# Three of the last batch's eight expert products issued ahead of its bias product, in PSUM banks of other stages

### What is the reference?

```python
def _L1_ffn_ref(x, tile_sigs, W, b):
    scores = jnp.einsum('bsd,td->bst', x, jnp.sign(tile_sigs))
    idx = jnp.argmax(scores, axis=-1)
    all_out = jnp.einsum('bsd,tde->bste', x, W) + b[None, None]
    out = jnp.take_along_axis(all_out, idx[:, :, None, None], axis=2)
    return out[:, :, 0, :]
...
x = x + _L1_attn_ref(_layernorm(x, axis=-1), ...)   # a state scan in two directions
x = x + _L1_ffn_ref(_layernorm(x, axis=-1), L1_ffn_tile_sigs, L1_ffn_W, L1_ffn_b)
```

### What was edited?

For the last batch, the first three of eight units (`AHEAD = 3`) are issued on TensorE right behind the logits, before the transpose of the choice and the bias product; the other five keep their place behind the bias. All eight units of that batch are spread over seven banks, 0, 1, 4, 5, 6, 2, 3 and again 0, with waits for the stages that had these banks; only the last unit waits for an addition of the same batch. The other batches are unchanged, and VectorE's order of work is too.

```diff
+AHEAD = 3
+LAST_BANKS = (0, 1, 4, 5, 6, 2, 3, 0)
...
+def y_bank(unit):
+    return unit % 2 if unit < (B - 1) * EX else LAST_BANKS[unit % EX]
+
+
+def y_left_by(unit):
+    if unit < (B - 1) * EX:
+        return unit - 2
+    earlier = [u for u in range(unit) if y_bank(u) == y_bank(unit)]
+    return earlier[-1] if earlier else -1
...
-        y_pair = lambda n: ps[:, n % 2, :].rearrange("p (e n) -> p e n", e=2)
+        y_pair = lambda n: ps[:, y_bank(n), :].rearrange("p (e n) -> p e n", e=2)
...
-                if unit >= 2:
-                    pe.wait_ge(y_used, unit - 1)
+                if y_left_by(unit) >= 0:
+                    pe.wait_ge(y_used, y_left_by(unit) + 1)
+                if b == B - 1 and y_bank(unit) in (5, 6):
+                    pe.wait_ge(scanned, 2 * B * N_HALF)
+                if b == B - 1 and y_bank(unit) == 4:
+                    pe.wait_ge(o_ready, B * T)
+                if b == B - 1 and y_bank(unit) in (2, 3):
+                    pe.wait_ge(gated, 2 * B)
                 for c in range(C):
-                    mm = pe.matmul(ps[:, unit % 2, :], xmT[:, c, t * P:(t + 1) * P], w3[:, c, 2 * pair:2 * pair + 2, :].rearrange("p e n -> p (e n)"),
+                    mm = pe.matmul(ps[:, y_bank(unit), :], xmT[:, c, t * P:(t + 1) * P], w3[:, c, 2 * pair:2 * pair + 2, :].rearrange("p e n -> p (e n)"),
                                    start=(c == 0), stop=(c == C - 1))
...
                         for b in ffn_batches(11, p):
                             ffn_logits(b)
+                            if b == B - 1:
+                                for n in range(AHEAD):
+                                    ffn_products(b, n)
                         for b in ffn_batches(12, p):
                             ffn_bias(b)
...
-                        if 0 <= n < EX:
+                        if (AHEAD if b == B - 1 else 0) <= n < EX:
                             ffn_products(b, n)
```

### Where does the old version spend its time?

The page is one execution under the profiler, slowest core; times in us unless marked ns, Lnnn a source line. Parts: engine busy times, 40 slices in busy tenths (PEclk is TensorE's granted clock), DMA queues, the critical chain, the costliest instruction groups (busy, mean ns, idle before and its releaser), DMA issues. The chain is left out here.

```text
span 1511.5 us, 31798 instructions
## 1 busy us (share of the span) xinstructions
PE 1296.2 (86%) x11784; PEld 801.9 (53%) x11784; DVE 1236.0 (82%) x3853; ACT 992.5 (66%) x1545; POOL 438.3 (29%) x372
## 2 busy tenths in 40 slices
PE   7999899999999998999968698688779689577746
PEld 4555456655665655666644485476357346334213
DVE  1254159999999998999999999999976877788983
ACT  5778678888788886888843454376596578544420
POOL 4011012222322223222221321312533533543440
PEclk9999999999999998999978899789989889677866
DMA  7878321333123311321115123115457256223320
GB/s 165 186 196 264 87 29 30 58 58 57 17 44 57 57 24 36 57 29 30 43 28 162 55 71 98 56 44 154 132 160 187 89 140 182 71 71 111 103 66 7
DMA packets 96857, 132.69 MB, mean 88 GB/s; under 512 B 20193, under 2 KB 80873, under 8 KB 93745
## 3 DMA queue, kind: packets, MB, share of 16 engines
q1 hardware_dynamic: 96688, 130.50, 34.0%
HBM read 124.95 MB, written 5.51 MB: 86 GB/s over the span
## 5 line engine op out<-in xcount | busy, mean ns | idle before, releaser
L1467 ACT ACTIVATE attn_arena<-ps 128x1024 f32<-128x1024 f32 x512 | 497.5, 1025 | 138.2 <-PE ps L466 134.6
L2131 DVE MATCH_REPLACE8 attn_late<-attn_shared,attn_late 128x256 f32<-128x256 f32 x1024 | 411.2, 409 | 0.0
L2128 DVE MAX8 attn_shared<-attn_late 128x8 f32<-128x256 f32 x1024 | 380.8, 414 | 11.4 <-ACT attn_late L1493 10.3
L466 PE MATMUL ps<-attn_arena 32*128 32x256 f32 x4096 | 341.7, 405 | 8.2 <-ACT attn_arena L1467 4.3
L480 PE MATMUL ps<-attn_arena 128*32 128x256 f32 x4096 | 277.7, 388 | 6.9 <-ACT attn_early L1475 3.1
L466 PEld LDWEIGHTS ps<-attn_arena 32*128 32x128 f32 x4096 | 230.1, 187 | 93.9 <-issue 64.6
L1331 POOL TENSOR_SCALAR attn_late<-attn_late 128x512 f32<-128x512 f32 x64 | 95.6, 1494 | 570.9 <-DVE attn_late L2131 570.9
L480 PEld LDWEIGHTS ps<-attn_arena 128*32 128x32 f32 x4096 | 108.7, 109 | 138.3 <-issue 60.5
L1344 POOL TENSOR_TENSOR attn_late<-attn_late 128x1024 f32<-128x1024 f32 x48 | 116.2, 2427 | 103.4 <-DVE ps L1953 100.7
L749 PE MATMUL ps<-attn_arena,attn_q 128*128 128x512 f32 x256 | 129.3, 638 | 11.7 <-DMA attn_arena<-ctxT 11.4
L771 PE MATMUL ps<-attn_arena 128*128 128x256 f32 x512 | 127.3, 394 | 0.0
(11 more groups left out here) (259 smaller groups left out, 1644.4 us busy)
## 6 DMA issues: line engine op xcount, KB each, us to landing
attn_arena<-ctxT SPq DMA_DIRECT2D x124, 256.0 KB, 4.6
attn_arena<-ctx SPq DMA_DIRECT2D x32, 512.0 KB, 4.1
attn_late<-rows SPq DMA_DIRECT2D x256, 64.0 KB, 2.3
attn_arena<-ctxV SPq DMA_DIRECT2D x15, 1024.0 KB, 12.6
attn_late<-maskT SPq DMA_DIRECT2D x20, 512.0 KB, 6.7
attn_late<-wide SPq DMA_DIRECT2D x64, 128.0 KB, 2.8
attn_early<-wide SPq DMA_DIRECT2D x64, 128.0 KB, 3.3
attn_arena<-maskT SPq DMA_DIRECT2D x12, 512.0 KB, 10.4
```

Of the source, the lines that this page charges most:

```text
L466: mm = pe.matmul(ps[:, first + j - 2 * i, u * S:(u + 1) * S], kx[n % 2][rows, k0:k0 + P], qpad[rows, n % GROUPS, b * S:(b + 1) * S], start ...
L1467: act.activation(probs[m % 2][:, 2 * i:2 * i + 2], ps[:, first:first + 2, :], ACT.Exp, scale=1.0 / 16.0).then_inc(exp_done, 1)
L2128: dve.max(top[:, t, turn], s[:, i, t] if turn == 0 else work[:, i, t]).then_inc(picked, 1)
L2131: dve.match_replace(work[:, i, t], top[:, t, turn], s[:, i, t] if turn == 0 else work[:, i, t], LOW).then_inc(picked, 1)
```

### How fast was the old version?

| | |
|---|---|
| time, median of 3 runs | 1510.01 us (1509.54 to 1517.35) |
| profiled execution, its own time | 1512.98 us |
| span of the profile | 1511.5 us |
| TensorE busy | 1296.2 us (86%) |
| VectorE busy | 1236.0 us (82%) |
| ScalarE, GpSimd busy | 992.5 us (66%), 438.3 us (29%) |
| granted TensorE clock over the span | 0.917 of full |
| from 1478 us on: TensorE, 32 product matmuls (L865) | 16.6 us, mean 684 ns |
| from 1478 us on: VectorE, additions of units (L1999, L2001), 2 for each of 8 | mean 484 ns |

### What was expected?

TensorE was taken to set the end: three units done at 1492.5 us, transpose, copy and bias until 1494.4, five units until 1503.0 instead of 1506.3, 3.3 us less. Predicted 1506.8 us, 1505.0 to 1510.3; within 0.5% 0.95.

### Faster or slower?

The change made the kernel a little faster: 1507.91 us against 1513.43 us before (medians of 22 runs each; 1504.75 to 1514.44 and 1507.62 to 1519.93). The medians lie 5.5 us apart, the means 3.9 us. The profiled execution took 1506.64 us with a span of 1505.1 us.

A forecast was written before the change was run, and what follows sets the result against it.

The forecast's parts named there:

- Bound by TensorE, not by its banks: End of the kernel: TensorE is the chain's last and longest piece, 16.55 us for 32 matmuls; VectorE needs 0.97 us a unit.
- Little is hidden; what counts is the clock.: After the logits: TensorE idles only 1.95 us; what counts is the busy stretch, and the clock, beginning about 5 us earlier.
- When the clock rises: Last batch: full clock 7.2 us after the logits begin, near 1490 us; if only at 1494.9, 0.7 us of gain remain.
- the twelve matmuls ahead: Three units moved behind the logits: about 6 matmuls at 0.86 us and 6 at 0.43 us, done at 1492.5 us.
- The twenty behind the bias product: Five units left behind the bias: 1.72 us each at full clock, ending at 1503.0 instead of 1506.3 us.
- The clock lasts through the pause before the bias product: Between transpose and bias: the short pause should not cost the clock, 1.00 earlier with TensorE busy 5.58 of 10 us.
- VectorE catches up: Last batch's additions: VectorE needs 0.97 us for a unit and has caught up by the end of TensorE's five units.
- The strongest way to the other side: Clock falls back or rises only at the last units: five units take 17.2 us, about 1519 us; slower 0.03.

### Why was the prediction right?

The forecast was a gain of 3.3 us and no change beyond 0.5%; measured were 3.6 us (2.0 to 5.4), 0.9976 of the time before. That the time itself fell so near the forecast (1507.9 us against 1506.8) is in part luck: the forecast started from a median of three executions, 1510.01 us, and 22 of them gave 1513.43, a shift as large as the gain. The main cause: for the last batch TensorE alone sets the end, and its work there was the same but began without the wait for the choice and ran more of the time at full clock. The stretch from the first logits matmul to the end of the last addition took 24.62 us before and 20.77 after; it is the measure in all that follows. About half of the 3.85 us is the wait that was filled (1.95 us). The other half (1.89 us) is the bias product, 2.04 to 1.10, the transpose of the choice, 0.60 to 0.23, and the 32 product matmuls, 16.55 to 15.97: nearly all of it is clock, but at equal clock the transpose still gained 0.17 us (0.40 to 0.23). A unit below is the product for two experts and half of the batch's rows, four matmul instructions in the trace; unread matmuls are added ones whose result nobody uses.

- **Bound by TensorE, not by its banks.** This held. Seven banks with no unit moved left the stretch at 24.56 us. TensorE had not waited for an addition: 1.72 us for a unit at full clock against VectorE's 1.04 (the forecast had 0.97, without the steps between its instructions).
- **"Little is hidden; what counts is the clock."** This was put too strongly. Held at full clock throughout by unread matmuls, the order before took 20.04 us and the changed order 17.93: 2.11 us for the covering alone, about half of the gain. The 1.95 us were in the sum all the same, so the total did not suffer.
- **When the clock rises.** The forecast let it rise 7.2 us after the logits began, because before it had risen 7.2 us after the bias product began. It rose after 5.6 us. A fixed delay is not what the runs show: with the wait for the choice filled by one unread matmul and nothing moved, it rose 9.9 us after the logits and 5.0 us after the bias product began, and the stretch was 23.47 us. In the nine traces in which the stretch began at half clock, and in one that lost the full clock in the wait for the choice, the rise came 2.9 to 5.6 us after the first of the products, or 5.0 to 7.6 us after the last pause of 0.5 us or more; the traces don't tell which of the two counts is the right one. The mis-sized term: the twelve matmuls ahead were to take 7.9 us and took 7.18. The twenty behind the bias product gave 0.2 us of that back, 8.79 us instead of 8.6.
- **The clock lasts through the pause before the bias product.** It did: with a pause of 0.54 us, the bias product took 1.10 us.
- **VectorE catches up.** It did: before the last unit's additions it waited 0.71 us for TensorE. Moving more units takes that margin away. With seven units ahead the stretch was 27.25 us, worse than before the change, because the additions cannot begin before the bias and then take 9 us.
- **The strongest way to the other side,** the clock falling back, did not occur here, but a nearby change brought it about. With three banks instead of seven TensorE waited 1.98 us for an addition, the clock fell to half for 3.4 us behind the wait, and the whole gain was gone: 24.92 us. With four banks the wait was 0.07 us and the clock stayed up.

The Trainium skill, in TensorE: Matmul & The Clock Gate, section "What's actually happening", says that the throttled state is the default and that activity lifts it, to one of two levels, and that the point of transition varies between runs. These traces agree as far as they go: the stretch began at 0.50 behind the thin work before it and reached 1.00 in unbroken work, and kernel by kernel the first product matmul preceded the rise by 2.9 to 5.6 us. How much that varies between executions of one kernel no trace here shows.

Three ahead is more than the gain needs. One unit ahead gave 20.85 us; at half clock one unit lasts 3.61 us, longer than the 1.95 us to cover. Four banks gave 21.52 us, of which at most 0.3 us can be put down to the banks. What stays open is what sets the moment of the rise; the profiles are one for each kernel, and no run was made to settle it. The gain itself does not hang on one trace: the four kernels with one to three units ahead, four or seven banks and no unread matmuls took 20.59 to 21.52 us, the two with the order before and no unread matmuls 24.56 and 24.62.

### What carries over to other kernels?

Where one engine sets the end, moving its work earlier gains only the idle time it fills, plus what its clock gives: sum its pieces at the clock that each will meet, and give the moment at which the clock rises a margin: 2.5 us and more between these kernels. One unit ahead of a choice did what three did, and seven took 6.5 us more than three, since the consumer could not start: move no more than covers the wait, and check the consumer's backlog. Filling TensorE's idle time with unread matmuls through the last 60 us, with one unit ahead and one before the bias, made the best kernel here, 0.9917 (0.9893 to 0.9941) of the time before, and 17.65 us for the last stretch.

### What did the runs show of the hardware?

- A pause can cost more than its length. A wait of 1.98 us in the middle of products at full clock was followed by 3.4 us at half clock, 1.74 us more on twenty matmuls. It need not: in a run with unread matmuls the clock stayed at 1.00 through a pause of 1.46 us and one of 0.77 us behind it.
- The clock can fall when the engine is busy again, and the same work before it does not always bring the fall. After a stretch busy 0.54 of 2 us, it stayed at 1.00 through the 1.03 us of logits, and fell about 1.2 us after they had begun, when products were already running (0.66 in that microsecond, then 0.50), for 3.4 us. With the order before and two unread matmuls behind the logits, the same 0.54 of 2 us came before them and the clock did not fall at all. With one trace each, what decides it stays open.
- Work for its own sake can pay. Matmuls that nobody reads, where TensorE had been idle, raised the mean clock between 60 and 30 us before the end from 0.50 (0.55 in the kernel after) to 0.94, and with the order of work unchanged the kernel took 0.9964 (0.9945 to 0.9984) of the time before.
